# A graph layer on one core: four scatter streams, a moved bias, one subtraction on VectorE and one mask product

## The diff under test

The 80 pairs are taken alternately from the first and second half of the order, so that the two scatters of a pair wait for those of the pair two before, on four streams with a semaphore for each half. The padding counts four streams instead of two, which makes 210 groups of four tiles instead of 209. The bias matmul moves from the src sums to the dst sum. The low src part is computed by VectorE from the PSUM that already holds the sum less the high part, where TensorE formed the sum a third time and ScalarE copied it. The eight mask products of a pair become one instruction over a mask table with another layout.

```diff
@@ -39,6 +39,9 @@
     NK = M * S2
     GR = 8
     PAD = GR - 1
+
+    HALF = M // 2
+    STREAMS = 2 * S2
     assert Q * EP == E and M * PAIR == EP and M % PM == 0 and M % IM == 0 and M <= P
     assert (Q * CH + NB * PAD) // GR <= P and P * GR <= 1024
     MARK = 8192
@@ -61,13 +64,13 @@
     G = 4
     RING = 4
     OHR = 8
-    tiles = (E + NB * (P - 1 + S2 * PAD)) // P
+    tiles = (E + NB * (P - 1 + STREAMS * PAD)) // P
     GROUPS = -(-tiles // G)
     T = GROUPS * G
     SPARE = T * P
     assert T % 2 == 0 and T // 2 <= 512
     FILL = 4
-    FREP = 11
+    FREP = 12
     FW = T * REC // (FILL * FREP)
     assert FW * FILL * FREP == T * REC and FW >= 2 * D2
...
@@ -187,8 +191,8 @@
         hi_i = work[:, O_ROW:O_ROW + EP].bitcast(I32)
         lo_i = work[:, O_ROW + EP:O_ROW + 2 * EP].bitcast(I32)
         offsets = work[0:M, O_ROW:O_RING].bitcast(BF16).rearrange("p (k s b m) -> p k s b m", s=S2, b=B1, m=PM)
-        masks = work[:, O_ROW:O_ROW + GR * EP].bitcast(BF16).rearrange("p (k t w) -> p k t w", k=GR, w=2)
-        masks_i = work[:, O_ROW:O_ROW + GR * EP].bitcast(I32).rearrange("p (k t) -> p k t", k=GR)
+        masks = work[:, O_ROW:O_ROW + GR * EP].bitcast(BF16).rearrange("p (m k w) -> p m k w", k=GR * PAIR, w=2)
+        masks_i = work[:, O_ROW:O_ROW + GR * EP].bitcast(I32).rearrange("p (m k c) -> p m k c", k=GR, c=PAIR)
         begun = work[0:NB, O_ROW + GR * EP:O_ROW + GR * EP + T // 2].bitcast(BF16)
         assert O_ROW + GR * EP + T // 2 <= O_X
         tile_block = begun[0:1, :].rearrange("p (g j) -> p g j", j=G)
...
@@ -488,14 +492,16 @@
             pool.wait_ge(filled, 16 * (FILL + 1))
             pool.wait_ge(rows_ready, 1)
-            for m in range(M):
-                pool.wait_ge(staged, m + 1)
+            for i in range(M):
+                h, k = i % 2, i // 2
+                m = h * HALF + k
+                pool.wait_ge(staged, i + 1)
+                if k:
+                    pool.wait_ge(scattered[h], 16 * S2 * k)
                 for s in range(S2):
-                    if m:
-                        pool.wait_ge(scattered[s], 16 * m)
                     pool.indirect_dma_start(
                         out=records, out_offset=bass.IndirectOffsetOnAxis(ap=rows[:, m * S2 + s:m * S2 + s + 1], axis=0),
-                        in_=stage[:, m % SR, s, :], in_offset=None).then_inc(scattered[s], 16)
+                        in_=stage[:, i % SR, s, :], in_offset=None).then_inc(scattered[h], 16)
             def gather(g, r, it):
@@ -597,11 +603,6 @@
                     nb, k, _ = now
                     act.wait_ge(less_high, nb + 1)
                     nc.scalar.copy(src_part(nb, 1), src_ps(k % XR)).then_inc(middle_ready, 1)
-                now = table(it, u, 3)
-                if now:
-                    nb, k, _ = now
-                    act.wait_ge(less_middle, nb + 1)
-                    nc.scalar.copy(src_part(nb, 2), src_ps(k % XR)).then_inc(low_ready, 1)
                 now = table(it, u, 1)
                 if now:
                     nb, k, round_ = now
@@ -613,8 +614,7 @@
                 from_ps = permuted_ps[u % 2][:, :].rearrange("p (j c) -> p j c", c=RC)
                 to = stage_bf[:, u % SR, :, :]
                 act.wait_ge(permuted, m + 1)
-                for s in range(S2):
-                    after(act, scattered[s], (m - (SR - 1)) * 16)
+                after(act, scattered[u % 2], (it * (U1 // 2) + u // 2 - (SR // 2 - 1)) * (16 * S2))
                 nc.scalar.copy(to[:, :, 0:KA], from_ps[:, :, 0:KA])
                 nc.scalar.copy(to[:, :, KA:KA + 2 * A], from_ps[:, :, 0:2 * A])
                 nc.scalar.copy(to[:, :, KA + 2 * A:LO], from_ps[:, :, 0:A])
...
@@ -716,7 +714,13 @@
                                 ALU.is_equal).then_inc(own_ready, 1)
             dve.wait_ge(consts_ready, 10)
+            for k, step in enumerate((S2 * P * GR, PAD)):
+                v.tensor_scalar(past_half[:, k:k + 1], row_iota[0:M, 0:1], float(HALF), float(step), ALU.is_ge,
+                                ALU.mult).then_inc(halves_ready, 1)
             v.tensor_copy(ident_bf[:, :], ident[:, :]).then_inc(idents_ready, 1)
+            dve.wait_ge(halves_ready, 2)
+            for s in range(S2):
+                v.tensor_scalar(delta[:, s, NB:B1], past_half[:, 0:1], float(SPARE + s * P * GR), None, ALU.add)
             v.tensor_scalar(minus_ident[:, :], ident[:, :], -1.0, None, ALU.mult).then_inc(idents_ready, 1)
             v.scalar_tensor_tensor(out=rank_m[:, :], in0=ident[:, :], scalar=float(MARK), in1=below[:, :], op0=ALU.mult,
                                    op1=ALU.add).then_inc(idents_ready, 1)
@@ -747,10 +751,10 @@
             dve.wait_ge(base_step, 6)
             v.tensor_copy(groups_bf[:, :, :], groups[:, :, :]).then_inc(base_step, 1)
             dve.wait_ge(base_ps, 1)
-            v.tensor_scalar(tiles_i[:, :], totals_ps, float(S2 * PAD + P - 1), None, ALU.add).then_inc(base_step, 1)
+            v.tensor_scalar(tiles_i[:, :], totals_ps, float(STREAMS * PAD + P - 1), None, ALU.add).then_inc(base_step, 1)
             v.scalar_tensor_tensor(out=delta[:, :, 0:NB], in0=groups[:, :, 0:NB], scalar=-float(GR),
                                    in1=before_ps.rearrange("m (s b) -> m s b", s=S2), op0=ALU.mult, op1=ALU.add).then_inc(base_step, 1)
-            v.tensor_scalar(total_f[:, :], total_ps, float(S2 * PAD + P - 1), None, ALU.add).then_inc(base_step, 1)
+            v.tensor_scalar(total_f[:, :], total_ps, float(STREAMS * PAD + P - 1), None, ALU.add).then_inc(base_step, 1)
             dve.wait_ge(base_step, 8)
             v.tensor_scalar(tiles_i[:, :], tiles_i[:, :], 7, None, ALU.logical_shift_right).then_inc(base_step, 1)
             dve.wait_ge(base_step, 11)
@@ -761,7 +765,9 @@
             v.scalar_tensor_tensor(out=delta[:, :, 0:NB], in0=starts[:, 0:NB].unsqueeze(1).to_broadcast([M, S2, NB]), scalar=float(P),
                                    in1=delta[:, :, 0:NB], op0=ALU.mult, op1=ALU.add).then_inc(base_step, 1)
             dve.wait_ge(base_step, 14)
-            v.tensor_scalar(delta[:, 1, 0:NB], delta[:, 1, 0:NB], float(PAD), None, ALU.add).then_inc(base_step, 1)
+            for s in range(S2):
+                last = v.tensor_scalar(delta[:, s, 0:NB], delta[:, s, 0:NB], past_half[:, 1:2], float(s * 2 * PAD), ALU.add, ALU.add)
+            last.then_inc(base_step, 1)
             v.tensor_copy(total_i[:, :], total_f[:, :]).then_inc(base_step, 1)
             dve.wait_ge(base_step, 16)
@@ -808,7 +814,7 @@
             v.tensor_scalar(rows[:, :], row_base[:, :], row_iota[:, 1:2], None, ALU.add).then_inc(rows_ready, 1)
             for k in range(GR):
-                v.tensor_scalar(masks_i[0:Q, k, :], slot_i[0:Q, :], float(k), float(0x3f803f80), ALU.is_equal, ALU.mult).then_inc(place_step, 1)
+                v.tensor_scalar(masks_i[0:Q, :, k, :], slot_i[0:Q, :].rearrange("p (m c) -> p m c", c=PAIR), float(k), float(0x3f803f80), ALU.is_equal, ALU.mult).then_inc(place_step, 1)
             dve.wait_ge(place_step, GR + 3)
             v.tensor_scalar(column[0:Q, :, :].rearrange("p t w -> p (t w)").bitcast(I32), place_i[0:Q, :], float(0x10001), None,
                             ALU.mult).then_inc(place_step, 1)
@@ -826,16 +832,22 @@
                     dve.wait_ge(tile_iota_ready, 1)
                     dve.wait_ge(base_step, 19)
                     v.tensor_scalar(begun[:, :], tile_iota, block_end[:, 0:1], None, ALU.is_ge).then_inc(base_step, 1)
+                now = table(it, u, 3)
+                if now:
+                    nb, k, _ = now
+                    dve.wait_ge(middle_ready, nb + 1)
+                    v.tensor_tensor(src_part(nb, 2), src_ps(k % XR), src_part(nb, 1), ALU.subtract).then_inc(low_ready, 1)
                 after(dve, permuted, m - 1)
-                cols = bass.ds(m * PAIR, PAIR)
+                own_pair = it * (U1 // 2) + (u % 2 * HALF + u // 2)
+                cols = bass.ds(own_pair * PAIR, PAIR)
                 v.tensor_tensor(hots[0:Q, r, :, :].rearrange("q c (h w) -> q c h w", w=2),
                                 slot_iota[0:Q, :].rearrange("q (h w) -> q h w", w=2).unsqueeze(1).to_broadcast([Q, PAIR, P // 2, 2]),
                                 column[0:Q, cols, :].unsqueeze(2).to_broadcast([Q, PAIR, P // 2, 2]), ALU.is_equal)
-                for k in range(GR):
-                    last = v.tensor_tensor(masked[0:Q, r, k, :, :].rearrange("q c (h w) -> q c h w", w=2),
-                                           parts[0:Q, cols, :].rearrange("q c (h w) -> q c h w", w=2),
-                                           masks[0:Q, k, cols, :].unsqueeze(2).to_broadcast([Q, PAIR, RC // 2, 2]), ALU.mult)
-                last.then_inc(masked_ready, 1)
+
+                v.tensor_tensor(masked[0:Q, r, :, :, :].rearrange("q k c (h w) -> q (k c) h w", w=2),
+                                parts[0:Q, cols, :].rearrange("q c h -> q (c h)").unsqueeze(1).to_broadcast([Q, GR, PAIR * RC]),
```

(36 more changed lines are left out.)

## The computation

```python
# x: 6250 nodes x 128; 100000 edges (src, dst) with 10 attributes; weights 266 x 128 for gate and candidate
z = jnp.concatenate([h[src], h[dst], edge_feat], axis=1)
g = jax.nn.sigmoid(z @ gate_w + gate_b)
c = jax.nn.softplus(z @ cand_w + cand_b)
agg = jax.ops.segment_sum(g * c, src, num_segments=h.shape[0])
agg_bn = (agg - mean(agg)) * jax.lax.rsqrt(var(agg) + BN_EPS) * bn_gamma + bn_beta
h_new = jax.nn.softplus(h + agg_bn)
return _layernorm(x + h_new, axis=-1)
```

## Baseline

| what | value |
|---|---|
| time, median of 3 runs | 1686.52 us (1684.91 to 1689.63) |
| profiled execution, own time | 1676.91 us |
| its span | 1675.2 us |
| TensorE busy (weight loads apart) | 1222.8 us (73%) |
| VectorE busy | 1276.3 us (76%) |
| ScalarE busy | 1173.2 us (70%) |
| GpSimd busy | 1112.3 us (66%) |
| first and last start of the scatters | 161.8 and 456.5 us |

### Its profile

The page is one execution under the profiler, slowest core; times in us unless marked ns, Lnnn a source line. Parts: engine busy times, 40 slices in busy tenths (PEclk is TensorE's granted clock), DMA queues, the critical chain, the costliest instruction groups (busy, mean ns, idle before and its releaser), DMA issues.

```text
span 1675.2 us, 38167 instructions
## 1 busy us (share of the span) xinstructions
PE 1222.8 (73%) x9159; PEld 991.8 (59%) x9160; DVE 1276.3 (76%) x2729; ACT 1173.2 (70%) x2124; POOL 1112.3 (66%) x1078
## 2 busy tenths in 40 slices
PE   7685999996377777777777777777777777777520
PEld 7563666664156666666666666666666666666410
DVE  7878777777457777777777777777777777777587
ACT  4101666664268888888888888888888888888455
POOL 1401566557677777777777777777777777777345
PEclk9897999997589999999999999999999999999765
DMA  5661333331144444444444444444444444445702
GB/s 124 225 264 56 113 117 121 119 115 64 67 107 114 110 114 112 113 114 111 114 113 113 113 113 110 113 113 113 113 108 111 112 113 113 115 109 103 118 0 77
DMA packets 190948, 187.90 MB, mean 112 GB/s; under 512 B 128893, under 2 KB 149451, under 8 KB 190789
## 3 DMA queue, kind: packets, MB, share of 16 engines
q0 software_dynamic: 47808, 130.61, 28.0%
q1 hardware_dynamic: 135746, 40.80, 10.7%
q10 hardware_dynamic: 7360, 16.07, 2.6%
HBM read 140.89 MB, written 46.44 MB: 112 GB/s over the span
## 4 chain that ended last, share of the span: by engine, by line
POOL 41%; issue 24%; PE 16%; DMA 9%; DVE 8%; ACT 1%; POOLq 0%; ACTq 0%; DVEq 0%; SPq 0%
POOL work L505 40%; DMA records<-work,rows 4%; PE turn_ps L1082 4%; PE z_ps L1042 3%; DMA work<-dst_table,late 2%; PE z_ps L1075 2%; PE z_ps L1043 2%; DMA late<-records 2%; DVE work L730 1%; DMA gamma_row<-in_L_gnn_bn_beta_dram 1%; PE z_ps L1027 1%; POOL records L496 1%; DVE work L967 1%; POOL own_a L540 1%; DVE row_base L783 1%
## 5 line engine op out<-in xcount | busy, mean ns | idle before, releaser
L505 POOL DMA_INDIRECT work<-dst_table,late x836 | 844.3, 1010 | 260.0 <-issue 252.0
L636 ACT ACTIVATE work<-work 128x1024 f32<-128x1024 f32 x627 | 671.9, 1072 | 0.2
L884 DVE TENSOR_TENSOR work<-z_ps,work 128x768 f32<-128x768 f32 x209 | 200.2, 958 | 265.8 <-PE z_ps L1110 265.6
L1129 PE MATMUL z_ps<-own_a,work 128*128 x2508 | 388.9, 278 | 0.0
L1110 PE MATMUL z_ps<-work,ident 128*128 128x256 f32 x418 | 147.0, 434 | 281.7 <-DMA work<-dst_table,late 281.6
L1129 PEld LDWEIGHTS z_ps<-own_a,work 128*128 128x128 bf16 x2508 | 250.5, 100 | 31.2
L496 POOL DMA_INDIRECT records<-work,rows x160 | 190.1, 1188 | 112.0 <-DMA records<-work,rows 51.5
L902 DVE SCALAR_TENSOR_TENSOR work<-work 128x1024 f32<-128x1024 f32 x209 | 255.1, 1221 | 0.1
L1110 PEld LDWEIGHTS z_ps<-work,ident 128*128 128x128 f32 x418 | 62.6, 189 | 320.6 <-DMA work<-dst_table,late 320.6
L877 DVE TENSOR_TENSOR work<-work,sum_ps 128x128 f32 x836 | 235.5, 282 | 4.8 <-DVE work L877 4.8
L1127 PE MATMUL z_ps<-w_stack,late 128*128 128x256 bf16 x836 | 232.8, 278 | 0.0
(11 more groups left out here) (191 smaller groups left out, 1573.1 us busy)
## 6 DMA issues: line engine op xcount, KB each, us to landing
records<-late ACTq DMA_DIRECT2D x4, 3344.0 KB, 28.2
late<-records SPq DMA_DIRECT2D x209, 64.0 KB
work<-dst_table,late POOLq DMA_INDIRECT x836
dst_table<-own_a SPq DMA_DIRECT2D x49, 128.0 KB, 1.7
work<-delta_d SPq DMA_DIRECT2D x8, 500.0 KB, 5.1
work<-in_edge_attr_dram SPq DMA_DIRECT2D x1, 3500.0 KB
x_in<-in_x_dram SPq DMA_DIRECT2D x48, 64.0 KB, 2.0
out_dram<-work SPq DMA_DIRECT2D x6, 448.0 KB
```

Source lines behind the costliest of these rows:

```text
L505: pool.indirect_dma_start(out=dst_rows[:, r, j, :], out_offset=None, in_=dst_table, in_offset=bass.IndirectOffsetOnAxis(ap=rec[:, r, j, DS ...
L636: nc.scalar.activation(to[:, b, :], source[:, b, :], function, **scaling).then_inc(logs_ready, 1)
L884: v.tensor_tensor(z[:, b, 0:(G - 1) * D2], z_ps[:, b, 0:(G - 1) * D2], dst_rows[:, r, 0:G - 1, :].rearrange("p j d -> p (j d)"), ALU.add). ...
L1129: mm = pe.matmul(to, hot_t[:, b, j * P:(j + 1) * P], src_parts[:, bass.ds(at[j] * (3 * D2) + k * D2, D2)], start=False, stop=k == 2 and j ...
```

## Measured

Faster: a run takes 1.5% less time than it did.

The changed kernel takes 1662.22 us, the median of four runs (1656.11 to 1662.89), where the kernel before took 1686.74 us beside it (1684.91 to 1689.63). The ratio is 0.9845, with a 95% interval of 0.982 to 0.987: 1.6% faster by this ratio, which is formed over all the runs, 1.5% by the two medians.

What follows compares the result with a forecast made beforehand. It took TensorE to pace most pairs at 3.45 us before, and a chain through VectorE, TensorE and ScalarE to bound them at 3.0 us after: 1686.5 - 25 - 10 + 5 = 1656 us, 1636 to 1677 in 8 cases of 10.

Steps and rivals of the forecast that it cites:

- TensorE paces most pairs before, and is relieved: In some 56 of the 80 pairs TensorE, busy 50.00 of 50 us, sets 3.45 us a pair; less work would leave 2.6 us.
- the third sum, which was to bring 0.97 us a block: In TensorE's block work, dropping this sum saves 0.97 us; with the bias matmul's 0.2 us, 0.9 us a pair.
- Pairs with table work would take 3.0 us, held by a chain from VectorE over TensorE and ScalarE back to VectorE; 25 us saved: First 56 pairs: VectorE waits for ScalarE's middle part behind staging copies, a chain across two pairs; 56 x 0.45 = 25 us saved.
- The last 24 pairs wait for landings; 10 us saved: Last 24 pairs: scatters of one stream start 3.16 us apart; four streams lift that wait to 2.75 us, 10 us saved.
- The mask product at 1.5 us, the subtraction at 0.4 us: VectorE's work a pair: one mask product takes 1.5 us in place of 1.97 for eight; subtraction from PSUM adds about 0.4.
- the strongest way to a slower kernel: Mask product loses the fast rate, takes 3 us; VectorE needs 4.1 us a pair, time near 1740 us; slower 0.05.
- One more group costs 5 us: In the loop over groups, one more group adds (844.3 + 260.0)/209 = 5.3 us.

## Review

### Why the prediction was right, and where its steps were off

The kernel became 24.5 us faster, where 30 us had been forecast. The main cause of the outcome is that the scatters of the 80 pairs take 261.0 us from first to last in place of 294.7: TensorE no longer paces the first 56 pairs (178.8 us in place of 196.3), and the last 24 lose part of their waits for landings and of their longest holds (82.2 us in place of 98.5). The gain needs two parts of the change together: with each scatter made to wait for its stream's last landing again the kernel took 1683.99 us, with the mask product split into eight again 1708.97 us, and the four streams put alone into the kernel before left it at 1684.13 us. What limits the gain is that GpSimd's scatters are held while VectorE runs operations with two SBUF inputs, 55.3 us in all.

That the sum came out near is in part luck. The prediction took 25 us off the first 56 pairs and 10 us off the last 24, and the traces show 17.5 and 16.3 us: the two errors cancel, and 35 us stand against 33.8. It added 5 us for the loop, and the traces show 15.0 us there and 4.6 us before the first scatter. By these two traces the kernel gained 14.5 us, by the medians 24.5 us, and in which stage the other 10 us lie isn't known. The 196.3 us of the first 56 pairs are firm: the kernel before with the padding alone has them again.

- **TensorE paces most pairs before, and is relieved.** Right. It was busy for all of 50 us and afterwards for 40.63, and eight pairs fell from 28.0 to 25.2 us. But the third sum, which was to bring 0.97 us a block, hardly counts once the rest is in. With the third sum back on TensorE and the bias moved, the kernel took 1660.54 us, no slower than the changed one, and GpSimd set the pace there too, with eight pairs in 26.4 us.
- **Pairs with table work would take 3.0 us, held by a chain from VectorE over TensorE and ScalarE back to VectorE; 25 us saved.** This step failed in its mechanism, and by a little in size. They take 25.2/8 = 3.15 us, and 17.5 us were saved. What paces them is GpSimd: it idles only the 0.30 us that stand before every scatter, and scatters that start during the 1.48 us mask product are held until 0.83 us after it. With a reduce of 1.45 us in the product's place VectorE was as busy, yet the kernel took 1629.72 us, some 30 us less. The prediction read 1.26 us from one scatter to the next as GpSimd's cost and left out what VectorE adds to it.
- **The last 24 pairs wait for landings; 10 us saved.** The wait was there, but it was half of the story. The prediction took them from 3.16 to 2.75 us a pair. By its own times they took 98.5/24 = 4.1 us a pair before, and they take 82.2/24 = 3.4 us after. The 98.5 us also held two scatters of 12.29 and 8.04 us, held through unbroken runs of compares and products. Lifting the landing wait alone, with eight products, left these pairs at 94.9 us, with scatters of 13.71, 6.81 and 6.81 us. TensorE's granted clock over these pairs was 0.70 before and 0.74 after, so it hardly differs. How the 16.3 us divide between shorter waits and shorter holds no run isolates.
- **The mask product at 1.5 us, the subtraction at 0.4 us.** Right: 1.486 and 0.425 us. So the strongest way to a slower kernel, a product of 3 us, did not come about.
- **One more group costs 5 us.** By itself it costs no more: the padding alone gave a ratio of 1.0017 (0.9995 to 1.004), about 3 us. But the gathers of the changed kernel took 15.0 us longer from first to last than those of the kernel before, 1114.0 us in place of 1099.0. All six kernels that take the pairs from two halves in turn had 1108.3 to 1119.2 us there, and the padding alone 1101.3 us, one profile each. That this goes with the order of the records is a guess; no run isolates it.

The first scatter started 4.6 us later in the changed kernel. The five kernels with the moved bias start it at 166.2 to 167.9 us and the three without at 161.8 to 164.9 us, one profile each. The 164.9 us are those of the kernel with nothing but the padding. How much of the 4.6 us comes from the change, and how much differs from one execution to the next, no run isolates.

### What to carry to other kernels

Before GpSimd's own DMA issue is taken at its undisturbed price, look in the timeline at what VectorE runs beside it. An indirect DMA that starts inside an operation with two SBUF inputs waits at least for the end of that operation, and where more follow without a gap it sometimes waits for the end of them all. Relieving one engine pays only as far as the next pacer, so a wait should be lifted together with what makes the next one long: here the streams alone were worth nothing, and without the single mask product the rest of the change cost 1.4%. One long operation beside GpSimd was better here than eight short ones without a gap: 1662.22 us against 1708.97 us.

### What the runs showed of the hardware

A scatter by indirect DMA takes 0.96 us on GpSimd undisturbed, with 0.30 us before the next. If it starts while VectorE runs a tensor_tensor with both inputs in SBUF, and more than about 0.14 us before its end, it ends 0.83 us after the end of that operation or of a later one in the same unbroken run; five scatters in all the traces, each started within 0.04 us of the operation's own start, were not held, and the first scatter of each kernel doesn't fit. In the changed kernel 3 of 58 scatters that had another such operation right behind theirs were held to the end of the run. With eight short products in the one's place it was 51 of 96. The longest hold lasted 12.9 us from the scatter's start to the end of VectorE's run (the scatter of 13.71 us, with four streams alone). What decides whether GpSimd gets in between two operations no run tells. A reduce of 1.45 us holds nothing: the 53 scatters that started inside one took 0.96 us.

The Trainium skill, page "SBUF — State Buffer", section "Who interferes with whom", says that `tensor_tensor` had not been seen to stall a DMA that GpSimd issues, and infers as the reason that making descriptors needs the write side. For these indirect DMAs the measurement decides otherwise: 1.83 and 2.08 us in place of 0.96. Which read of GpSimd is held, for instance that of the row numbers, no run here tells apart.
